# Self attention's row maxima reduced head by head instead of two heads at a time

## What was changed

Self attention's units now count by head as well. The reduction of 128 x 1024 becomes two of 128 x 512, each released by its own product and each signalling; each product waits for the reduction of the same head in the unit before. The number of products and their sizes stay.

```diff
--- before.py
+++ after.py
@@ -246,8 +246,7 @@
     def unit_of(b, p, t):
 
 
-        n, own = (pairs(b, p) - 1) * TT + t, (pairs(B, 0) - 1) * TT
-        return n + max(0, n - own)
+        return 2 * ((pairs(b, p) - 1) * TT + t)
 
     def halves_of(b):
 
@@ -971,18 +970,14 @@
                 s = p % SLOTS
                 if t == 0:
                     pe.wait_ge(stk[s], STK[b, p])
-                n, each = unit_of(b, p, t), crossed(b) and (b, p, t) != (B, 0, 0)
-                if n > 0 and not each:
-                    pe.wait_ge(sc_free, n)
+                n = unit_of(b, p, t)
                 width = max(256, P * (t + 1)) if crossed(b) else S
                 for r in range(2):
-                    if each:
+                    if n > 0:
 
                         pe.wait_ge(sc_free, n - 1 + r)
-                    last = T.matmul(sco[:, r, 0:width], qst[0:96, s, r, P * t:P * t + P],
-                                    kst[0:96, r if crossed(b) else 0, s, 0:width], start=True, stop=True)
-                    if crossed(b) or r == 1:
-                        last.then_inc(sc_full, 1)
+                    T.matmul(sco[:, r, 0:width], qst[0:96, s, r, P * t:P * t + P],
+                                    kst[0:96, r if crossed(b) else 0, s, 0:width], start=True, stop=True).then_inc(sc_full, 1)
 
             def first_maxima(t):
 
@@ -1657,9 +1652,9 @@
                                                scale=1.0, scalar=NEG, op0=ALU.add, op1=ALU.max,
                                                accum_out=mx[:, p % 2, TT * r + t:TT * r + t + 1]).then_inc(sc_free, 1)
                     return
-                dve.wait_ge(sc_full, unit_of(b, p, t) + 1)
-                V.tensor_reduce(mx[:, p % 2, :].rearrange("p (r t) -> p r t", r=2)[:, :, t], sco[:, :, :],
-                                AX.X, ALU.max).then_inc(sc_free, 1)
+                for r in range(2):
+                    dve.wait_ge(sc_full, unit_of(b, p, t) + r + 1)
+                    V.tensor_reduce(mx[:, p % 2, TT * r + t:TT * r + t + 1], sco[:, r, :], AX.X, ALU.max).then_inc(sc_free, 1)
 
             def sums_of(G):
                 dve.wait_ge(pv_free, G + 1)
```

## What the kernel has to compute

```
q = rope(x @ wq)  # 16 heads of 32
k = rope(x @ wk)  # 8 KV heads of 32, each used by 2 query heads
v = x @ wv
scores = einsum('bhsd,bhtd->bhst', q, k_e) * inv_sqrt_d     # 512 x 512 a head
scores = scores + final_mask                                # causal
probs  = softmax(scores, axis=-1)
out    = einsum('bhst,bhtd->bhsd', probs, v_e) @ wo
x = layernorm(x + out)
```

## Baseline

| | before |
|---|---|
| time, median of 3 | 1114.27 us (1112.7 to 1114.49) |
| profiled execution, span | 1115.2 us |
| PE busy | 1029.7 us (92%) |
| DVE busy | 754.1 us (68%) |
| ACT busy / POOL busy | 481.9 us (43%) / 431.2 us (39%) |
| granted clock of TensorE, mean | 0.983 |
| 200 to 300 us: PE / DVE busy | 94.11 / 72.92 us |
| 380 to 455 us: PE / DVE busy | 66.99 / 57.10 us |
| chain of waits, DVE att_mx L1661 | 4% of the span |

### One profiled run, no edit

How to read it: one execution, slowest core, us unless ns; L and a number is a source line. 1 busy time by engine, 2 the same in 40 slices (tenths; PEclk the granted TensorE clock), 3 DMA queues, 4 the chain that set the end, 5 groups by cost and what they waited for, 6 DMA issues and landing times.

```text
span 1115.2 us, 17521 instructions
## 1 busy us (share of the span) xinstructions
PE 1029.7 (92%) x6280; PEld 665.8 (60%) x6280; DVE 754.1 (68%) x1560; ACT 481.9 (43%) x587; POOL 431.2 (39%) x462
## 2 busy tenths in 40 slices
PE   8899899998999888989888988998999999999995
PEld 7545455554555444556455555655647888888884
DVE  7678759667865778558866876896675646464535
ACT  3343444654465455545754665575352212112110
POOL 3448675976697545123242323222256100000000
PEclk9899999999999989999999999999999999999998
DMA  6731576386636763647675575747546303011021
GB/s 233 219 84 29 128 217 186 96 236 192 194 86 168 200 170 106 164 90 176 166 168 132 120 185 140 174 118 184 128 90 211 106 1 107 7 38 39 1 76 39
DMA packets 92618, 145.16 MB, mean 130 GB/s; under 512 B 22507, under 2 KB 39795, under 8 KB 92275
## 3 DMA queue, kind: packets, MB, share of 16 engines
q1 hardware_dynamic: 83218, 116.49, 40.1%
q0 software_dynamic: 8000, 26.75, 8.6%
q10 hardware_dynamic: 1312, 0.79, 0.2%
HBM read 78.09 MB, written 23.73 MB: 91 GB/s over the span
## 4 chain that ended last, share of the span: by engine, by line
PE 68%; DVE 17%; issue 4%; DMA 4%; ACT 4%; SPq 2%; ACTq 0%; POOL 0%; DVEq 0%; POOLq 0%
PE att_pv L1045 12%; PE att_scores L982 8%; PE att_pv L1298 7%; PE att_scores L1298 7%; PE att_scores_T L1328 7%; PE att_scores_T L1018 6%; PE att_scores_T L966 6%; PE att_scores_T L968 5%; PE att_scores_T L967 5%; DVE att_mx L1661 4%; PE att_scores_T L1163 2%; DVE att_scores L1656 2%; DVE att_nf_zone L1816 2%; DMA att_probs<-nf_x 1%; ACT att_probs L1465 1%
## 5 line engine op out<-in xcount | busy, mean ns | idle before, releaser
L1465 ACT ACTIVATE att_probs<-att_scores_T 128x1024 f32<-128x1024 f32 (+2 forms) x256 | 217.6, 884 | 156.7 <-PE att_scores_T L1018 154.2
L1045 PE MATMUL att_pv<-att_probs,att_v 128*32 128x512 f32 (+3 forms) x1024 | 213.5, 532 | 0.6 <-POOL att_probs L843 0.4
L1045 PE MATMUL att_pv<-att_probs,att_ones 128*32 128x512 f32 (+3 forms) x1024 | 213.4, 532 | 0.0
L1661 DVE TENSOR_REDUCE att_mx<-att_scores 128x2 f32<-128x1024 f32 x124 | 151.5, 1222 | 88.1 <-PE att_scores L982 87.1
L982 PE MATMUL att_scores<-att_k_stack,att_q_stack 96*128 96x256 f32 (+1 forms) x504 | 167.0, 403 | 27.7 <-DVE att_mx L1661 21.9
L1018 PE MATMUL att_scores_T<-att_q_stack,att_k_stack 97*128 97x512 f32 (+2 forms) x512 | 141.6, 387 | 8.6 <-ACT att_v L1371 2.1
L1656 DVE CUSTOM_DVE_ANT_0 att_scores<-att_scores,att_cmask 128x128 f32<-128x128 f32 (+3 forms) x256 | 121.0, 511 | 38.3 <-PE att_scores L982 36.5
L843 POOL TENSOR_SCALAR_AFFINE_SELECT att_probs<-att_probs 128x256 f32<-128x256 f32 x128 | 57.3, 448 | 190.6 <-ACT att_probs L1465 187.8
L982 PEld LDWEIGHTS att_scores<-att_k_stack,att_q_stack 96*128 96x128 f32 x504 | 87.0, 193 | 72.2 <-DVE att_mx L1661 31.5
L1018 PEld LDWEIGHTS att_scores_T<-att_q_stack,att_k_stack 97*128 97x128 f32 x512 | 87.3, 193 | 51.8 <-issue 18.6
L1555 ACT ACTIVATE att_probs<-att_scores 128x512 f32<-128x512 f32 x44 | 26.3, 598 | 206.8 <-PE att_scores L1298 206.8
(11 more groups left out here) (262 smaller groups left out, 2095.3 us busy)
## 6 DMA issues: line engine op xcount, KB each, us to landing
att_q_stack<-att_q_hi SPq DMA_DIRECT2D x128, 128.0 KB, 3.1
att_probs<-nf_x SPq DMA_DIRECT2D x28, 352.0 KB, 3.7
att_nf_home<-nf_reciprocals POOLq DMA_DIRECT2D x48, 176.0 KB, 4.8
att_q_stack<-att_q_lo SPq DMA_DIRECT2D x64, 128.0 KB, 3.6
att_k_stack<-att_k_hi SPq DMA_DIRECT2D x64, 128.0 KB, 3.4
att_nf_home<-nf_x SPq DMA_DIRECT2D x20, 352.0 KB, 3.6
w_nf<-att_nf_zone SPq DMA_DIRECT2D x192, 22.0 KB, 2.6
att_k_stack<-att_k_hi SPq DMA_DIRECT2D x64, 64.0 KB, 3.4
```

What stands on the lines that cost most here:

```text
L1045: last = T.matmul(pv[HD * j:HD * j + HD, sums, q0:S], lhs, pr[:, at:at + S - q0], start=(t == 0), stop=(t == TT - 1))
L1465: A.activation(probs_of(b, r)[:, 1024 * h:1024 * h + w], bank[:, 0:w], ACT.Exp, scale=SCALE).then_inc(st_free, 1)
L1661: V.tensor_reduce(mx[:, p % 2, :].rearrange("p (r t) -> p r t", r=2)[:, :, t], sco[:, :, :], AX.X, ALU.max).then_inc(sc_free, 1)
```

## Measured

The edit hardly moved the run time (-0.45%).

The changed kernel takes 1109.39 us (median of 19 runs, 1102.97 to 1115.11) against 1113.91 us of the kernel before (19 runs, 1110.86 to 1120.46), a ratio of 0.9955 with a 95% interval of 0.994 to 0.9971: faster by 0.45%, some 5 us by the ratio.

What follows compares the result with a forecast made beforehand. TensorE was taken to bound the kernel where the change acts. Some 10 us from shorter waits against 4.5 us for added VectorE work gave about -5.5 us: 1109 us predicted, range 1102 to 1117.

Steps and rivals of the forecast that it cites:

- What bounds the stretch: Self attention, 200 to 300 us: TensorE bounds, busy 94.11 of 100 us; prize is 31 waits before score products, 21.9 us.
- The gain of one loop: Self attention's score products and maxima: two steps of up to 0.24 us, about 0.33 us per wait, some 10 us.
- The cost of the second reduction: VectorE's maxima in self attention: two reductions some 1.38 us against 1.222, 0.154 us more a unit, 19 us added work.
- a busier VectorE: Self attention: most of VectorE's 19 us falls into idle time; a quarter, 4 to 5 us, charged for delaying its other work.
- The way to the other side: Second score product waits itself, 0.25 us refill each time, most of 19 us delays TensorE: about 1121 us; slower 0.14.
- The clock as a rival: Follow-up experiments' rival for the whole kernel: handover worth nothing, TensorE was granted the full clock for longer; no chance given.

## Afterwards

### Why the prediction was right, and which of its terms were off

The main cause of the outcome is the shorter loop between TensorE's score products and VectorE's maxima in self attention. A unit is one tile of 128 queries for both heads of a pair. Before, its two products waited for one reduction of both heads; handed over by head, the reduction starts one product earlier and the next unit's first product is released one reduction earlier. With the two maxima split but handed over by unit as before, the kernel took 1117.42 us, 0.22% more than before (interval -0.05% to +0.50%); with the handover by head it took 1109.39 us, 0.45% less (0.29% to 0.60% less). The handover is thus worth 0.67%, about 7.4 us by the midpoints (from one end of the intervals to the other, some 3 to 12 us); the cost of the split, about 2.5 us by the midpoint, is not clear of nothing by the times.

1. **What bounds the stretch: right.** The prediction named TensorE's gaps ahead of these products as the prize, 21.9 us in 31 waits. They fell to 7.1 us in 9. Where TensorE had projections between two units nothing changed: the fourth pair of heads of the first sequence took 13.69 us in every profile.

2. **The gain of one loop: right in size.** Forecast: two steps of up to 0.24 us, less 0.154 us for the second reduction, 0.33 us a loop. In the sixth pair of heads of the second and of the third sequence, which holds one loop, the early start alone took off 0.23 us, the early release alone 0.25 us, both 0.46 us, and the split cost 0.06 us: 0.40 us net, to 0.01 us in two profiles of either kernel. For all of self attention 1115.30 us with the early start alone and 1111.70 us with the early release alone, against 1117.42 us with neither, show the same order; their intervals overlap with each other and with that of neither, so the sizes of the two parts rest on the traces.

3. **The cost of the second reduction: much too high.** This term of the sum was mis-sized. The prediction took the 688 ns of a lone instruction of 512 columns twice and had 0.154 us a unit, 19 us of VectorE. A reduction of 512 columns does take 682 ns, but in a row they overlap: 124 units were busy for 159.0 us instead of 151.5, so 0.06 us a unit and 7.5 us in all (7.6 in the second profiles). The Trainium skill, "Vector Engine (DVE) Microarchitecture Reference", section 5.2, gives some 75 ns an instruction after overlap for back-to-back built-in operations on integer streams; the 60 ns here lie near it.

4. **How much of the loops' gain reaches the end: about half, and for a reason that the prediction did not have.** It charged 4 to 5 us for a busier VectorE. The split costs only some 2.5 us in all, by the midpoint of the run with the split alone, and this includes the loops it lengthens. But 31 loops at 0.46 us are 14.3 us, and the handover brought about 7.4 us. What is missing was in part given back to engines that had not become faster. In both profiles of the changed kernel the second pair of heads of the second sequence is longer (22.29 and 22.43 us against 20.53 and 20.54). TensorE arrives earlier at the output projection and waits 0.9 us for GpSimd's cut of its operand, which stands behind a DMA and other work of the NF4 rounding, and two NF4 passes on the chain of waits take 1.0 us longer (3.35 against 2.35 us) as they now lie beside a longer GpSimd instruction. This is the only such stretch whose chain was followed. In 23 of the 32 pairs the clock was full in both profiles of either kernel; on the mean, those of them that grew did so by 4.5 us together and those that shrank by 5.4 us. So a net of -5.5 us was forecast and about -5 measured, with the loops' gain (31 at 0.40 us net, 12.4 us against 10) and the loss behind it (some 7 us against 4.5) both larger than forecast: that the sum came out so close is partly luck.

5. **The way to the other side (a wait of its own for the second product, with 0.25 us of refill each time, about 1121 us): did not come.** The second product's load does wait, 0.41 us in the loop shown of the changed kernel, but it lies under the first product: the two span 0.88 us, where before there were 0.39 us of idle time and 0.73 us of products. In that loop the wait replaces a longer one. That it never adds one elsewhere was not looked at wait by wait; the time, 0.45% less than before, bounds it.

6. **The clock as a rival: refuted for the medians, not for a single profile.** The mean granted clock was 0.9850 over 29 runs of the kernel before (of the later series) and 0.9840 over 19 of the changed one, so it was no higher in the faster kernel. In single executions it matters: the first two profiles differed by 9.0 us, of which up to 5.1 us can have come from 10.2 us less at 1.2 GHz ahead of cross attention; in the second two the changed kernel had more of that, 27.3 against 13.7 us, and was still 1.6 us shorter (1108.5 against 1110.1 us). With half of the time at 1.2 GHz taken off, the most that it can have cost, self attention's 32 pairs last 425.0 and 423.9 us in the two profiles before, 422.2 and 419.5 us in those of the changed kernel, and 427.0 us with the maxima split but handed over by unit.

What stays open is which part of the missing 7 us lies in loops that had slack of their own and never cost 0.46 us, and which was given back. That the changed kernel's seventh pair of the first sequence holds a stretch at 1.2 GHz in both profiles (19.6 against 16.6 us), while the kernel before had one in the second pair (12.3 against 9.2 us), about cancels; the cause of either was not tried. Nor was it tried why the eighth pair of that sequence is 1.8 to 2.0 us shorter (8.19 against 10.01 and 10.17 us); with the split alone it was already at 8.85 us.

### What to carry to other kernels

Where two engines hand a single buffer back and forth, handing it over in halves shortens the loop at both ends, and costs the split only the spacing of two instructions in a row, not a lone instruction's duration: read that from a group's total busy time. Multiply the gain of one loop by the number of loops only up to the next wait; here about half of it reached the end, and the chain of waits after the change names who took part of the rest. When the whole effect is below the scatter of single executions, compare repeated stretches of the traces at full clock, of which those with one loop repeat to 0.01 us here, and leave the medians to decide the total.

### What the runs showed of the hardware

A VectorE pass over bf16 can stand still for as long as a GpSimd instruction beside it runs: two NF4 passes of 128x1408 took 1.08 us alone, 2.35 us beside a GpSimd instruction of 1.54 us and 3.35 us beside one of 2.42 us, which is 1.27 and 2.27 us more. By the Trainium skill, "SBUF — State Buffer", section "Terms", the two engines share a pair of ports that one of them holds for a whole instruction while the other is blocked; the trace agrees, with 1.27 of 1.54 and 2.27 of 2.42 us. In the eight profiles the 199 such passes up to 455 us that had no GpSimd instruction beside them took 0.57 to 0.59 us each.

So when VectorE's list moves by a microsecond, the same pass can cost a microsecond more or less. The 36 passes over the NF4 zone took 34.3 and 29.6 us in two profiles of the kernel before and 27.1 and 29.2 us in two of the changed one. In the first two profiles this hid the 7.5 us that the split added (VectorE busy 754.1 and 754.4 us), in the second two it did not (750.8 and 757.1 us), so the lower total of the passes is scatter and not shown to be the change's doing.
